# Weighting with 64-token stationary tiles on two column tiles, and two thirds of the next keys ahead of the feed-forward output at pair 0

## The diff under test

The weighting takes 64 tokens (one window) as a stationary tile, on two column tiles, in place of 32 tokens on four. And TensorE makes the first two parts of the next keys before it waits for the second exponential and makes the output; ScalarE stores the first part before it evacuates the output, and the second after it.

```diff
@@ weigh (TensorE)
-                for part in range(4):
-                    tok_ = slice(32 * part, 32 * part + 32)
+                for half in range(2):
+                    tok_ = slice(64 * half, 64 * half + 64)
                     mm(pv[tok_, at:at + NH * VC], probs[0:C, p % 2, NH, tok_],
-                       vrest[:, 2 * p + part // 2, :, :].rearrange("p i d -> p (i d)"),
-                       start=True, stop=False, skip_group_check=True, tile_position=(0, 32 * part))
+                       vrest[:, 2 * p + half, :, :].rearrange("p i d -> p (i d)"),
+                       start=True, stop=False, skip_group_check=True, tile_position=(0, 64 * half))
                 for i in range(NH):
-                    for part in range(4):
-                        tok_ = slice(32 * part, 32 * part + 32)
+                    for half in range(2):
+                        tok_ = slice(64 * half, 64 * half + 64)
                         last = mm(pv[tok_, at + i * VC:at + (i + 1) * VC],
-                                  probs[:, p % 2, i, tok_], vmain[:, 2 * p + part // 2, i, :],
+                                  probs[:, p % 2, i, tok_], vmain[:, 2 * p + half, i, :],
                                   start=False, stop=True, skip_group_check=True,
-                                  tile_position=(0, 32 * part))
+                                  tile_position=(0, 64 * half))
@@ strip (TensorE)
                     if p == 0:
+                        if ahead:
+                            make_keys(n + 1, 0)
+                            make_keys(n + 1, 1)
                         if b2:
                             pe.wait_ge(exp_ready.sem, exp_ready.at(n, 2))
                             output(n - 2, 0)
                             output(n - 2, 1)
-                        if ahead:
-                            make_keys(n + 1, 0)
-                            make_keys(n + 1, 1)
@@ strip (ScalarE)
                     exponents(n, p, on)
                     if p == 0:
+                        if ahead:
+                            store_keys(n + 1, 0)
                         if b2:
                             output(n - 2, 0)
                             output(n - 2, 1)
                         if ahead:
-                            store_keys(n + 1, 0)
                             store_keys(n + 1, 1)
```

## The computation

```python
# windows of 8 x 8 queries, 12 x 12 keys (144), 6 heads of 16
qs, ks, vs = map(split_heads, (qs, ks, vs))
attn = jnp.einsum('bqd,bkd->bqk', qs * SCALE, ks) + rel_pos_emb(qs * SCALE, rel_height, rel_width)
attn = jax.nn.softmax(attn, axis=-1)
out = jnp.einsum('bqk,bkd->bqd', attn, vs)            # the weighting
out = jnp.einsum('oc,bchw->bohw', proj_w, out) + proj_b
x = x + out
h = jax.nn.relu(_qlinear(_ln_t(t), W1, b1))           # float8 e5m2 factors
t = t + _qlinear(h, W2, b2)                           # the feed-forward output
```

## The kernel as it stood

| | |
|---|---|
| time, median of 3 | 1049.15 us (1047.81 to 1058.58) |
| profiled execution: time, span | 1053.84 us, 1051.5 us |
| spans of the 8 cores | 1023.4 to 1051.5 us |
| mean granted TensorE clock | 0.913 to 0.923 |
| PE matmul, PE weight load busy | 868.0 us (83%), 680.3 us (65%) |
| VectorE, ScalarE, GpSimd busy | 72%, 53%, 37% |

### Profiler output for the unedited kernel

The page is one execution under the profiler, slowest core; times in us unless marked ns, Lnnn a source line. Parts: engine busy times, 40 slices in busy tenths (PEclk is TensorE's granted clock), DMA queues, the critical chain, the costliest instruction groups (busy, mean ns, idle before and its releaser), DMA issues.

```text
span 1051.5 us, 49027 instructions; the slowest of 8 cores (1023.4 to 1051.5 us)
## 1 busy us (share of the span) xinstructions
PE 868.0 (83%) x20469; PEld 680.3 (65%) x20469; DVE 760.3 (72%) x2548; ACT 556.7 (53%) x1119; POOL 390.3 (37%) x626
## 2 busy tenths in 40 slices
PE   4798988989879998889889998898886895667664
PEld 3476767777767777777677776777775884334333
DVE  5544768677776867768786786876777596899993
ACT  2333453646546463645646455463553572578776
POOL 1212233442525254242634425352022000377776
PEclk9779999999998999999999999999996996778765
DMA  8534424345252535344243352423208020022211
GB/s 226 97 64 65 83 55 82 64 91 106 52 110 50 99 67 91 89 69 111 50 111 77 78 115 46 103 48 94 69 29 272 31 92 2 1 90 92 83 69 61
DMA packets 113572, 86.33 MB, mean 82 GB/s; under 512 B 88754, under 2 KB 98802, under 8 KB 113130
## 3 DMA queue, kind: packets, MB, share of 16 engines
q1 hardware_dynamic: 113354, 83.20, 35.5%
HBM read 46.77 MB, written 26.43 MB: 70 GB/s over the span
## 4 chain that ended last, share of the span: by engine, by line
PE 60%; DVE 18%; issue 11%; ACT 5%; SPq 3%; DMA 2%; POOL 1%; ACTq 0%; DVEq 0%; POOLq 0%
PE scores_x L745 9%; PE flipped L764 8%; PE bank L724 7%; PE pv L790 4%; PE pv L784 3%; PE misc L817 3%; PE bank L693 3%; SPq L440 3%; PE bank L702 3%; PE bank L727 3%; DVE z8c L1939 2%; PE flipped L943 2%; DVE z L1939 2%; PE bank L682 2%; PE flipped L954 2%
## 5 line engine op out<-in xcount | busy, mean ns | idle before, releaser
L1679 DVE TENSOR_REDUCE maxes<-scores_x 128x6 f32<-128x864 f32 x128 | 133.5, 1043 | 63.9 <-PE scores_x L745 63.7
L2087 POOL TENSOR_SCALAR x_new<-x_new,mv_xs,rs_y 120x96 f32<-120x96 f32 x126 | 86.2, 699 | 249.2 <-DVE rs_y L1537 249.2
L745 PE MATMUL scores_x<-keys,queries 64*64 64x144 f32 x3072 | 131.6, 298 | 23.5 <-DVE shifted L1687 11.6
L1261 ACT ACTIVATE probs<-flipped 128x512 f32<-128x512 f32 x128 | 76.7, 600 | 110.6 <-PE flipped L767 109.7
L724 PE MATMUL bank<-xt,wq 97*32 97x64 f32 x3072 | 120.5, 230 | 17.4 <-issue 10.5
L764 PE MATMUL flipped<-ident,shifted 128*128 128x128 f32 x768 | 130.1, 288 | 1.5 <-issue 1.4
L727 PE MATMUL bank<-xr,wq 97*32 97x64 f32 x3072 | 121.6, 230 | 11.6 <-issue 11.3
L745 PEld LDWEIGHTS scores_x<-keys,queries 64*64 64x64 f32 x3072 | 94.8, 136 | 49.1 <-issue 43.3
L1258 ACT ACTIVATE probs<-flipped 128x384 f32<-128x384 f32 x128 | 62.4, 488 | 114.6 <-PE flipped L764 109.0
L724 PEld LDWEIGHTS bank<-xt,wq 97*32 97x32 f32 x3072 | 99.6, 116 | 34.8 <-issue 33.7
L1687 DVE TENSOR_TENSOR shifted<-scores_x,maxes 128x768 f32<-128x768 f32 x128 | 121.3, 948 | 0.0
(11 more groups left out here) (241 smaller groups left out, 1895.6 us busy)
## 6 DMA issues: line engine op xcount, KB each, us to landing
vmain<-v_kept SPq DMA_DIRECT2D x96, 102.0 KB, 2.4
v_kept<-v_new SPq DMA_DIRECT2D x17, 430.3 KB
x_new<-x_dram SPq DMA_DIRECT2D x16, 409.2 KB, 4.0
xn_kept<-xn SPq DMA_DIRECT2D x16, 388.0 KB, 3.5
x_tok<-tok_dram SPq DMA_DIRECT2D x16, 384.0 KB, 3.7
x_kept<-x SPq DMA_DIRECT2D x16, 384.0 KB
keys<-kst SPq DMA_DIRECT2D x96, 53.2 KB
queries<-xn_kept SPq DMA_DIRECT2D x13, 388.0 KB, 4.9
```

Of the source, the lines that this page charges most:

```text
L745: last = mm(score[e][64 * j:64 * j + 64, g * NKEY:(g + 1) * NKEY], queries[64 * e:64 * e + 64, par, g, w, :], keys[64 * e:64 * e + 64, g, ...
L1261: run(probs[:, p % 2, NG:NH + 1, :].rearrange("p i n -> p (i n)"), flipped[:, 1, :], ACT.Exp).then_inc(exp_ready.sem, 1)
L1679: V.tensor_reduce(maxes[:, p % 2, :, :], sc, AX.X, ALU.max).then_inc(max_ready.sem, 1)
L2087: last = P.tensor_scalar(x_new[:, t, 0:C], x_new[:, t, 0:C], mv_xs[0:XP, t, 0:1], rs_y[0:XP, AT_X + t:AT_X + t + 1], ALU.subtract, ALU.mult)
```

## Expected

The prediction took the middle strips to be bound by TensorE's order of work, with 60% of the chain on PE. Keys 12, weighting 7 and issue 4 summed to 23 us, 1049 to 1026 us, range 1008 to 1044.

## Measured

Change in run time: -2.8%.

| | before | after |
|---|---|---|
| time, median | 1051.78 us (1047.81 to 1058.58) | 1022.35 us (1020.51 to 1024.74) |
| ratio, 95% interval | | 0.9715 (0.9653 to 0.9777) |
| profiled execution: time, span | 1053.84, 1051.5 us | 1024.03, 1021.9 us |
| slowest core: PE busy; span less PE busy | 868.0; 183.5 us | 884.3; 137.6 us |
| mean of cores 4 to 7: PE busy; span less PE busy | 862.4; 166.9 us | 879.1; 133.2 us |

In the profiled execution of before, cores 0 to 3 ran slower than cores 4 to 7, so gaps and busy times are compared on cores 4 to 7, wherever a main reading rests on them.

The account below looks back on a forecast made before the run.

Parts of the forecast that it names:

- The weighting: Per pair, 28 records twice as wide replace 56; a 64-wide load costs less than two 32-wide ones, saving 7 us.
- way to slower: Two column tiles in flight make each 64-wide record cost four of today's: about 1097 us; chance of slower 0.07.
- Issue: On TensorE, 7,168 fewer instructions cut the 14.0 us of issue waits before the 17-column matmuls by a third, 4 us.
- The keys: At pair 0, keys made ahead of the output fill TensorE's 0.95 us idle time; over thirteen strips, 12 us saved.

## Review

### Why the prediction was right, and where its terms were not

The measured 1022.35 us (ratio 0.9715, 0.9653 to 0.9777) lies 4 us under the predicted 1026 us and inside 1008 to 1044 us. The sum of 23 us saved was near the measured 29 us, but in part by luck: one term had the wrong sign and one was far too small, and these two errors nearly cancelled.

- **The main cause** is the loss of TensorE's issue gaps, pauses for which the profile shows no semaphore, and it comes with the 64-token tiles. Those tiles alone took the kernel to 0.9834 of before (0.9749 to 0.9919), although they make the weighting itself longer (0.98 us in place of 0.73 us at one place of the timelines). The gaps fell from a mean of 30.5 us to 5.1 us per core between 80 and 750 us. In the whole change TensorE's time without work fell by 33.7 us and its busy time rose by 16.7 us (these are means of cores 4 to 7).
- **The weighting: wrong in sign.** The prediction counted 7 us saved, on the ground that a 64-wide load would cost less than two 32-wide ones. The 17-column matmuls became 24.2 us busier (83.0 to 107.2 us). A record now starts 27 ns after the one before it, in place of 8.9. With 32-wide tiles on two column tiles only, a record took 16.2 ns: about 1.8 of the factor is the halved number of tiles in flight, 1.7 the width. The prediction had this as its way to slower, with a factor of 4 per record, 83.0 us more of busy time and some 60 us of them on the chain. The mechanism was there, with a factor of 3.0 and 24.2 us, and was outweighed.
- **Issue: the mis-sized term.** The prediction took 4 us, a third of the 14.0 us of gaps ahead of the 17-column matmuls. It looked at one line only. Such gaps also lay ahead of the query and score matmuls, which the change doesn't touch, and most of them went: over all lines from 30.5 to 6.8 us, 23.7 us less (means of cores 4 to 7).
- **The keys: right as a mechanism, worth nothing alone.** The prediction put 12 us on moving two thirds of the keys ahead of the output. With the keys moved alone, the wait for the exponential was gone, but the kernel stayed at 0.9974 of before (0.9924 to 1.0024), as the gaps grew from 30.5 to 46.4 us. Beside the wide tiles the same move was worth 1.2%, 12.5 us by the difference of two ratios whose intervals overlap. The step that failed was to add the two parts: with narrow tiles, time saved elsewhere on TensorE comes back as gaps.

The gaps are waits for instructions. TensorE's instructions come in by packets of 16,384 bytes, 256 instructions each, and the gaps end where such a block ends: counted in TensorE's order of instructions, 283 of the 308 gaps over 0.3 us of before (eight cores, 80 to 750 us) end 187 to 189 after a multiple of 256, and 395 of 412 with the keys moved alone. TensorE goes on a median of 1.44 us after a packet came in. Of the blocks of before 283 of 1,131 came late; in the changed kernel, which spends 56 instructions fewer on each weighting and takes longer over it, 50 of 943. The Trainium skill, in "Runtime: NRT & Kernel Launch", section "Instruction fetch mechanics", says that instructions are fetched in 16 KiB blocks of 256 and that crossing a block is mostly hidden. The block size agrees with this case: 7,168 instructions fewer went with 28 packets fewer on the instruction queue (164 to 136), 256 each. That crossings are hidden holds for the changed kernel, where one in nineteen shows a gap, and not for the kernel before, where one in four does.

What makes one block late and the next not was not isolated. The number of instructions counts: leaving out three heads, still in narrow tiles, cut the gaps from 46.4 to 26.1 us. But it isn't all. Adding 7,168 instructions to the change as one-column matmuls brought the gaps only to 13.0 us, in a kernel slowed to 1083.0 us, and that kernel passes more records in 600 us (15,398) than the one without three heads (13,907), which has twice the gaps. And an added large matmul of 0.30 us per pair cost 1.2% with the narrow tiles and 0.9% with the wide ones, where a plain limit on the pace would have hidden it in the first.

The Trainium skill, in "TensorEngine Tiling (Array Packing)", section "Key Properties", says that different tiles can load weights and multiply in parallel. The runs agree: the same narrow matmuls started 8.9 ns apart on four column tiles and 16.2 ns apart on two.

### What to carry to other kernels

Add up the "issue" gaps of an engine over all its lines before costing a change to one of them, and count its instructions from gap to gap: here nearly all gaps lay a multiple of 256 instructions apart, which told that they were waits for the next block. Where TensorE runs long streams of small matmuls, cutting their number can pay in places that the change doesn't touch, even when the matmuls left take longer. In such a kernel a wait removed elsewhere may be worth nothing until the stream is thinned, so measure parts of a change alone and together. Widening a tile to save records has a price: fewer tiles in flight and longer loads made a wide record here cost three narrow ones, where it does the work of two.

### What was not expected of the hardware

- A semaphore increment by itself on TensorE's queue cost up to 0.15 us: nine of them put two transposes 1.39 us apart, and 7,168 took the kernel from 1022.35 to 2157.44 us, while the 112 instructions of a narrow weighting pass in 0.73 us, 6.5 ns each. The mean granted clock of its cores was 0.586 to 0.590, where the change had 0.918 to 0.932, and its matmuls were busy 1483.1 us in place of 884.3, so the increments are not all of the 1135 us.
- 28 one-column fp8 matmuls on four column tiles take 0.34 us in the timeline and make the wide records after them slower (0.88 in place of 0.83 us for 24).
- An added matmul that puts 0.30 us ahead of each weighting, 38 us over 128 pairs, raised TensorE's busy time in the change by only 18.9 us (879.1 to 898.0, means of cores 4 to 7) and its time by 0.9% by the ratios. The mean granted clock of the cores was 0.924 to 0.931 there, and 0.918 to 0.932 in the change. Where the rest went is not shown.
- In the kernel before, a quarter of TensorE's instruction blocks came late, by a median of 0.74 us and at most 2.7 us, and the waits stood in the profile under "issue" at whatever line the block happened to begin.
